# Expert stage with tokens stationary and split f16 down products, and a new order of the later half

**Trace summary.** One profiled execution on the slowest core, in us unless ns is written; L12 is line 12 of the kernel. 1 busy time (PEld: TensorE's weight loads), 2 busy tenths in 40 slices (PEclk: granted clock), 3 DMA queues, 4 the chain that ended last, 5 costly groups with the idle time before them and its releaser, 6 DMA issues.

```text
span 439.8 us, 8237 instructions; the slowest of 8 cores (432.5 to 439.8 us)
## 1 busy us (share of the span) xinstructions
PE 413.6 (94%) x3329; PEld 222.2 (51%) x3329; DVE 329.0 (75%) x455; ACT 241.7 (55%) x293; POOL 49.9 (11%) x99
## 2 busy tenths in 40 slices
PE   3999999898999989999999998899999999999996
PEld 1445444334555534444444443335556477777773
DVE  3486289869778989989999778884278569888843
ACT  4545363346899941177764566468999254343210
POOL 9331000000000002313215300000000000000000
PEclk9889999989899999999999999989999999888999
DMA  7976979986558350536146233000364994989310
GB/s 217 298 250 168 230 178 231 222 255 188 195 153 279 147 192 26 113 80 178 31 82 207 64 95 108 1 1 3 99 192 130 311 355 143 288 290 309 133 38 24
DMA packets 44678, 71.49 MB, mean 163 GB/s; under 512 B 4297, under 2 KB 16586, under 8 KB 44514
## 3 DMA queue, kind: packets, MB, share of 16 engines
q1 hardware_dynamic: 44066, 69.92, 54.8%
q10 hardware_dynamic: 576, 1.05, 0.7%
HBM read 57.22 MB, written 1.05 MB: 132 GB/s over the span
## 4 chain that ended last, share of the span: by engine, by line
PE 77%; ACT 8%; DMA 5%; DVE 5%; issue 3%; SPq 1%; POOL 0%; DVEq 0%; ACTq 0%
PE banks L556 13%; PE banks L558 13%; PE banks L557 13%; PE banks L858 7%; PE banks L672 5%; PE banks L697 5%; PE banks L725 5%; ACT probs L1014 4%; PE banks L792 3%; PE banks L730 3%; DMA k_stack<-stage 3%; PE banks L810 2%; ACT raw L992 2%; DMA raw<-in_w1T 2%; DVE maxima L1140 1%
## 5 line engine op out<-in xcount | busy, mean ns | idle before, releaser
L1140 DVE TENSOR_REDUCE maxima<-banks 128x2 f32<-128x1024 f32 x64 | 74.5, 1216 | 5.8 <-PE banks L672 5.8
L1014 ACT ACTIVATE probs<-banks 128x1024 f32<-128x1024 f32 x64 | 61.8, 1026 | 4.0 <-PE banks L697 3.5
L966 ACT ACTIVATE stage<-banks,qkv_bias 128x512 f16<-128x512 f32 x32 | 22.0, 688 | 67.5 <-PE banks L558 64.1
L672 PE MATMUL banks<-k_stack,q_stack 97*128 97x512 f16 x128 | 34.1, 393 | 7.6 <-DVE maxima L1140 3.7
L1380 DVE SCALAR_TENSOR_TENSOR stage<-banks,qkv_bias,stage 128x512 f16<-128x512 f32 x32 | 23.8, 747 | 22.6 <-ACT stage L966 22.6
L697 PEld LDWEIGHTS banks<-q_stack,k_stack 99*128 99x128 f16 x384 | 25.5, 99 | 27.4 <-ACT probs L1014 18.7
L556 PE MATMUL banks<-ctx_hl,w_hi 128*128 128x512 f16 x96 | 37.7, 392 | 0.5 <-issue 0.5
L558 PE MATMUL banks<-ctx_hl,w_lo 128*128 128x512 f16 x96 | 37.8, 393 | 0.0
L557 PE MATMUL banks<-ctx_hl,w_hi 128*128 128x512 f16 x96 | 37.6, 391 | 0.0
L697 PE MATMUL banks<-q_stack,k_stack 99*128 99x128 f16 (+1 forms) x384 | 35.9, 240 | 1.7 <-ACT probs L1014 1.0
L725 PE MATMUL banks<-probs,v 128*32 128x128 f32 (+1 forms) x768 | 35.3, 318 | 0.0
(11 more groups left out here) (201 smaller groups left out, 902.4 us busy)
## 6 DMA issues: line engine op xcount, KB each, us to landing
raw<-in_gu SPq DMA_DIRECT2D x10, 1024.0 KB, 5.6
k_stack<-stage SPq DMA_DIRECT2D x72, 128.0 KB, 3.7
raw<-in_w1T SPq DMA_DIRECT2D x6, 1024.0 KB, 6.1
raw<-in_w2T SPq DMA_DIRECT2D x6, 1024.0 KB, 7.4
v<-in_gu SPq DMA_DIRECT2D x6, 1024.0 KB, 12.4
raw<-in_w SPq DMA_DIRECT2D x5, 1024.0 KB, 5.8
k_stack<-in_dw SPq DMA_DIRECT2D x5, 1024.0 KB, 7.4
q_stack<-stage SPq DMA_DIRECT2D x24, 128.0 KB, 4.2
```

The lines of the kernel that those rows point to most:

```text
L672: mm = nc.tensor.matmul(pairs[MAX_PAIR[st]][:, i, :], q_stack[0:ROWS_MAX, h, P * t:P * t + P], k_stack[0:ROWS_MAX, h, S * c:S * c + S], st ...
L966: nc.scalar.activation(stage[:, j % STAGES, 0, :], bank[pair_bank(st)], ACT.Identity, bias=bias)\
L1014: nc.scalar.activation(probs[:, i_st % 2, 2 * j:2 * j + 2, :], pairs[j][:, :, :], ACT.Exp, scale=SCALE).then_inc(exp_done.sem, 1)
L1140: nc.vector.tensor_reduce(maxima[:, g, 2 * j:2 * j + 2, t:t + 1].rearrange("p h o -> p (h o)"), pairs[MAX_PAIR[st]][:, :, :], AX, ALU.max) ...
```

**Starting point.**

- median of 3 runs: 432.07 us (429.36 to 440.35)
- profiled execution: 439.8 us span, slowest of 8 cores (432.5 to 439.8)
- TensorE matmul busy: 413.6 us, 94%
- VectorE busy: 329.0 us, 75%
- ScalarE busy: 241.7 us, 55%
- GpSimd busy: 49.9 us, 11%
- transfers: 71.49 MB, mean 163 GB/s

**Task.**

```python
topk_weights = take_along_axis(routing_weights, router_indices)      # 2 of 8 experts
gate_up = x @ gate_up_proj[e] + gate_up_proj_bias[e]                 # 512 -> 1024
gate = minimum(gate_up[..., ::2], 7.0)
up = clip(gate_up[..., 1::2], -7.0, 7.0)
inter = (up + 1.0) * gate * sigmoid(1.702 * gate)
down = inter @ down_proj[e] + down_proj_bias[e]                      # 512 -> 512
out[token] += topk_weight * down
```

**Modification.** In the expert stage the tokens become stationary and the weights move, 512 columns at a time; gate and up come out with tokens on the partitions. Their biases, as high and low f16 rows, are added by one matmul with rows that select the expert. The routing weight is multiplied into the intermediate, which is then transposed on TensorE and kept as f16 parts; the down weights are split into f16 parts too, and all experts' down products and their bias gather in one PSUM bank, added to the residual once. The list of steps now has the expert stage step by step, and the later part of layer 0 and all of layer 1 are ordered anew.

```diff
-            def gate_up(e):
-                b = 2 * (e % 2)
...
-                    for f in range(GC):
-                        cols = slice(MI * u + P * f, MI * u + P * f + P)
-                        mm = product(bank[b + u][:, P * f:P * f + P],
-                                     lambda k: gu_buf[e % 4][:, 0, k, cols], lambda k: gu_buf[e % 4][:, 1, k, cols],
-                                     lambda k: ex_hi(k), lambda k: ex_lo(k))
-                    mm.then_inc(done, 1)
+            def gate_up(e, u):
...
+                nc.tensor.matmul(bank[b], chosen[:, P * e:P * e + P], gub_hl[:, MI * u:MI * u + MI], start=True, stop=False)
+                after(pe, gulo_made, f"{'gu'[u]}{e}")
+                cols = slice(MI * u, MI * u + MI)
+                weights = gu_buf[e % 4]
+                for k in range(KC):
+                    nc.tensor.matmul(bank[b], ex_hi(k), weights[:, 0, k, cols], start=False, stop=False)
+                    nc.tensor.matmul(bank[b], ex_hi(k), weights[:, 1, k, cols], start=False, stop=False)
+                    mm = nc.tensor.matmul(bank[b], ex_lo(k), weights[:, 0, k, cols], start=False, stop=(k == KC - 1))
+                mm.then_inc((gate_done, up_done)[u], 1)
...
+            def transpose_inter(e):
...
+                for k in range(GC):
+                    mm = nc.tensor.matmul(bank[4 + e % 2][:, P * k:P * k + P], inter[e % 2][:, P * k:P * k + P], ident[:, :],
+                                          is_transpose=True, start=True, stop=True)
...
             def down(e):
...
-                weights = chunked(slot(f"d{e}"))
                 for k in range(GC):
-                    mm = nc.tensor.matmul(bank[4 + e % 2], inter[e % 2][:, P * k:P * k + P], weights[:, k, :],
-                                          start=(k == 0), stop=(k == GC - 1))
+                    cols = slice(P * k, P * k + P)
+                    nc.tensor.matmul(bank[7], interT[n][:, 0, cols], w_high[:, k, :], start=False, stop=False)
+                    nc.tensor.matmul(bank[7], interT[n][:, 0, cols], w_low[:, k, :], start=False, stop=False)
+                    mm = nc.tensor.matmul(bank[7], interT[n][:, 1, cols], w_high[:, k, :],
+                                          start=False, stop=(e == E - 1 and k == GC - 1))
...
-            def accumulate(e):
-                dve.wait_ge(down_done, e + 1)
-                dve.wait_ge(acc_made, e + 1)
-                nc.vector.scalar_tensor_tensor(xres[:, 0, :], bank[4 + e % 2], cws[:, e:e + 1], xres[:, 0, :],
-                                               ALU.mult, ALU.add).then_inc(acc_made, 1)
+            def clip_gate(e):
...
+                nc.vector.tensor_scalar(gate[e % 2], bank[2 * (e % 2)], LIMIT * WS, None, ALU.min).then_inc(gate_made, 1)
+            def clip_up(e):
...
+                nc.vector.tensor_scalar(up[e % 2], bank[2 * (e % 2) + 1], (LIMIT + 1.0) * WS, (1.0 - LIMIT) * WS,
+                                        ALU.min, ALU.max).then_inc(up_made, 1)
+            def weigh(e):
...
+                nc.vector.scalar_tensor_tensor(inter[e % 2], up[e % 2], cw[:, e:e + 1], gate[e % 2], ALU.mult, ALU.mult)\
+                    .then_inc(inter_made, 1)
+            def inter_lo(e):
...
+                nc.vector.tensor_tensor(interT[e % 2][:, 1, :], bank[4 + e % 2], interT[e % 2][:, 0, :], ALU.subtract)\
+                    .then_inc(ilo_made, 1)
```

The start of the new list of the stage:

```diff
-    P.1.0 N.1.3.2 W.1.3.3 P.1.1 O.1.0 s.normE.0 O.1.1 n.normE.0 N.1.3.3 O.1.2 load.u2 load.d0 exlo inputs O.1.3
-    gateup experts
+    P.1.0 gbias load.d1 O.1.0 load.g2 P.1.1 s.normE.0 N.1.3.2 N.1.3.3 n.normE.0 split.d0 O.1.1 exlo split.u2 O.1.2
+    inputs split.d1 O.1.3 Gg.0 split.g2 exbias gate.0 split.g4 up.0 glu.0 load.d2 mix.0 Gg.1 gate.1 split.d2 Gu.0
+    gate.2 Gg.2 glu.1 T.0 load.g4 Gu.1 split.u3 load.g3 split.g3 up.1 Gu.2 load.u3 split.u4 up.2 mix.1 load.u4
```

More of the change, by code:

```diff
@@ L104 @@
 LAYER0_ATTENTION = """
[L105 to L109, removed]
@@ L110 @@
-    s.norm2.2 n.norm2.1 K.1.2.2 K.1.0.2 O.0.3 C.0.1 R.0.0 n.norm2.2 K.1.1.2 s.norm2.3 U.0.0 n.norm2.3 K.1.3.0 C.0.2
-    R.0.1 K.1.3.1 C.0.3 A.0.0
+    S.0.0.0 means bo.0 tern.0 load.t0 S.0.0.1 load.t1 load.t2 W.0.0.0 S.0.0.2 maskrow W.0.0.1 tern.1 S.0.0.3 load.t3
+    rows.0.2 W.0.0.2 S.0.1.0 tern.2 W.0.0.3 N.0.0 load.t4 S.0.1.1 W.0.1.0 S.0.1.2 load.x1 W.0.1.1 tern.3 S.0.1.3
+    load.t5 W.0.1.2 rows.0.3 S.0.2.0 tern.4 W.0.1.3 N.0.1 S.0.2.1 load.t6 W.0.2.0 S.0.2.2 W.0.2.1 S.0.2.3 tern.5
+    W.0.2.2 S.0.3.0 W.0.2.3 S.0.3.1 N.0.2 W.0.3.0 tern.6 S.0.3.2 W.0.3.1 tern.7 N.0.3.0 load.t7 N.0.3.1 S.0.3.3
@@ L112 @@
+    N.0.3.2 w.K1 W.0.3.2 W.0.3.3 P.0.0 O.0.0 P.0.1 s.norm2.0 load.K1 O.0.1 N.0.3.3 late.0 n.norm2.0 O.0.2 s.norm2.1
+    C.0.0 s.norm2.2 K.1.0.2 n.norm2.1 K.1.2.2 O.0.3 C.0.1 K.1.2.0 R.0.0 s.norm2.3 K.1.3.0 U.0.0 n.norm2.2 R.0.1
+    C.0.2 K.1.1.2 n.norm2.3 K.1.3.1 C.0.3 A.0.0
 """
 LAYER0_NET = """
-    U.0.1 K.1.1.0 load.V1 Z.0.0 R.0.2 K.1.2.1 R.0.3 A.0.1 U.0.2 b2 Z.0.1 K.1.0.1 G.0.0 bias.1 U.0.3 A.0.2 Z.0.2
-    G.0.1 A.0.3 K.1.1.1 K.1.3.2 Z.0.3 G.0.2 s.norm1.0 w.V1 s.norm1.1 s.norm1.2 G.0.3 n.norm1.0 s.norm1.3 n.norm1.1
@@ L117 @@
-    n.norm1.2 n.norm1.3 load.Q1 load.O1 w.Q1 K.1.0.0 V.1.3.1 X.1.0 X.1.1 mask X.1.2 X.1.3 V.1.2.0 late.1 Q.1.0 w.O1
-    Q.1.3
+    U.0.1 R.0.2 K.1.1.0 Z.0.0 b2 K.1.2.1 A.0.1 U.0.2 Z.0.1 load.V1 R.0.3 mask K.1.3.2 bias.1 K.1.0.1 G.0.0 load.Q1
+    A.0.2 U.0.3 Z.0.2 G.0.1 A.0.3 Z.0.3 K.1.1.1 s.norm1.0 G.0.2 s.norm1.1 n.norm1.0 w.V1 load.O1 s.norm1.2 n.norm1.1
+    G.0.3 s.norm1.3 n.norm1.2 w.Q1 n.norm1.3 V.1.3.1 late.1 V.1.2.0 X.1.0 X.1.1 X.1.2 load.g1 X.1.3 K.1.0.0 bo.1
+    Q.1.0 w.O1 Q.1.3 Q.1.1
@@ L127 @@
-    M.1.3.3.1 M.1.3.3.0 E.1.3.3.1 E.1.3.3.0 M.1.1.1.0 rows.1.1 V.1.1.0 S.1.0.0 V.1.3.0 S.1.0.1 W.1.0.0 rows.1.2
-    load.u1 S.1.0.2 W.1.0.1 load.g0 S.1.0.3 W.1.0.2 S.1.1.0 W.1.0.3 L.1.3 S.1.1.1 split.g1 W.1.1.0 S.1.1.2 W.1.1.1
-    load.u0 S.1.1.3 rows.1.3 split.u1 W.1.1.2 S.1.2.0 W.1.1.3
+    M.1.0.3.1 M.1.0.0.0 M.1.0.1.0 E.1.0.3.1 Q.1.2 E.1.0.0.0 V.1.3.2 M.1.0.3.0 M.1.1.3.1 E.1.0.1.0 E.1.0.3.0 V.1.2.1
+    M.1.0.2.0 M.1.0.2.1 M.1.2.1.1 E.1.0.2.0 V.1.1.1 M.1.2.1.0 E.1.0.2.1 E.1.0.1.1 E.1.0.0.1 M.1.1.1.1 M.1.0.1.1
@@ L130 @@
+    M.1.2.0.1 M.1.2.0.0 V.1.2.2 M.1.1.0.1 M.1.0.0.1 M.1.2.3.1 V.1.0.0 E.1.3.0.1 M.1.1.3.0 M.1.2.2.1 load.u1
+    M.1.3.0.1 M.1.3.2.1 V.1.0.1 E.1.3.2.1 M.1.1.0.0 E.1.3.1.1 M.1.3.1.1 M.1.1.2.0 M.1.2.2.0 M.1.3.0.0 E.1.3.0.0
+    M.1.3.1.0 E.1.3.1.0 M.1.1.2.1 V.1.3.0 L.1.0 M.1.3.2.0 rows.1.0 E.1.3.2.0 M.1.2.3.0 E.1.3.3.1 M.1.3.3.1 V.1.0.2
+    E.1.3.3.0 M.1.3.3.0 M.1.1.1.0 V.1.1.2 L.1.3 S.1.0.0 V.1.1.0 S.1.0.1 W.1.0.0 S.1.0.2 W.1.0.1 S.1.0.3 W.1.0.2
 """
 LAYER1_ATTENTION = """
-    S.1.2.1 split.g0 W.1.2.0 S.1.2.2 W.1.2.1 S.1.2.3 W.1.2.2 split.u0 load.g2 S.1.3.0 W.1.2.3 S.1.3.1 N.1.3.0
@@ L134 @@
-    W.1.3.0 S.1.3.2 W.1.3.1 S.1.3.3 W.1.3.2 N.1.3.1
+    S.1.1.0 rows.1.1 W.1.0.3 rows.1.2 S.1.1.1 rows.1.3 W.1.1.0 split.g1 load.g0 N.1.0 S.1.1.2 W.1.1.1 S.1.1.3
+    split.u1 W.1.1.2 load.u0 S.1.2.0 load.u2 W.1.1.3 load.d0 S.1.2.1 W.1.2.0 split.g0 S.1.2.2 W.1.2.1 S.1.2.3 N.1.1
+    W.1.2.2 split.u0 S.1.3.0 N.1.2 W.1.2.3 N.1.3.0 N.1.3.1 S.1.3.1 W.1.3.0 S.1.3.2 W.1.3.1 S.1.3.3 W.1.3.2 W.1.3.3
 """
 EXPERTS = """
-    P.1.0 N.1.3.2 W.1.3.3 P.1.1 O.1.0 s.normE.0 O.1.1 n.normE.0 N.1.3.3 O.1.2 load.u2 load.d0 exlo inputs O.1.3
@@ L139 @@
-    gateup experts
+    P.1.0 gbias load.d1 O.1.0 load.g2 P.1.1 s.normE.0 N.1.3.2 N.1.3.3 n.normE.0 split.d0 O.1.1 exlo split.u2 O.1.2
+    inputs split.d1 O.1.3 Gg.0 split.g2 exbias gate.0 split.g4 up.0 glu.0 load.d2 mix.0 Gg.1 gate.1 split.d2 Gu.0
+    gate.2 Gg.2 glu.1 T.0 load.g4 Gu.1 split.u3 load.g3 split.g3 up.1 Gu.2 load.u3 split.u4 up.2 mix.1 load.u4
+    split.g5 D.0 glu.2 Gu.3 mix.2 gate.3 split.u5 Gg.3 up.3 T.1 load.g5 Gg.4 gate.4 up.4 Gu.4 mix.3 load.u5 mix.4
+    glu.3 split.d4 split.d3 T.2 Gg.5 glu.4 D.1 gate.5 split.d5 T.3 up.5 Gu.5 D.2 split.g6 T.4 mix.5 glu.5 split.u6
@@ L140 @@
+    D.3 gate.6 load.d3 split.d6 split.g7 up.6 glu.6 mix.6 load.d4 load.d5 split.u7 gate.7 load.u6 Gg.6 load.g6
+    load.d6 T.5 glu.7 Gu.6 up.7 D.4 load.g7 load.u7 mix.7 Gg.7 T.6 load.d7 split.d7 Gu.7 out D.5 T.7 final D.6 D.7
 """
@@ L147, in schedule @@
         steps.append(step)
-        if step[0] == "W" and step[2:] in [(g, SC - 1) for g in range(NG - 1)]:
-            steps.append(("N", *step[1:3], None))
     return steps
@@ L159 @@
 LOADS = ["c0", "V0"] + [st[1] for st in STEPS if st[0] == "load" and st[1][0] != "x"]
-EXPERT_LOADS = [f"{k}{e}" for e in range(E) for k in "gud"]
+LAST_VALUES = STEPS.index(("W", 1, NG - 1, SC - 1))
+LATE_LOADS = [st[1] for st in STEPS[LAST_VALUES:] if st[0] == "load"]
+SPLITS = [st[1] for st in STEPS if st[0] == "split"]
 W_SLOT = {"K0": 0, "O0": 0, "Q1": 0, "V0": 1, "K1": 1, "O1": 1, "Q0": 2, "V1": 2}
@@ L247, in program @@
         sb(n, [P, NT], F32) for n in ("gsum", "grms", "gmax", "gclip", "grec", "gmul", "gback"))
[L248 removed]
```

(188 more changed lines are left out.)

63 lines of the change are left out of this document (32 added, 31 removed).

**Outcome.** The kernel now needs 0.57% more time.

| | before | after |
|---|---|---|
| median of 20 runs each | 431.7 us | 435.35 us |
| ratio of the times, 95% interval | | 1.0057 (1.0031 to 1.0084) |
| execution with the profile | 439.8 us span | 433.6 us span (435.15 us) |
| TensorE matmul busy | 413.6 us | 403.6 us |
| VectorE busy | 329.0 us | 337.3 us |

The change made the kernel 0.6% slower, some 2.5 us; 8 us less had been forecast. The ratio leaves out executions over 1.5% above the fastest of their kernel, 2 of 20 before and 8 of 20 after. The one execution of the kernel before that had been profiled then was among its slowest, 440.35 us against a median of 432: its span is no measure of this kernel, and the two spans in the table must not be subtracted.

What follows compares the result with a forecast made beforehand. TensorE was taken to bound the kernel where the change acts. The expert stage's 8 us plus 2 for the new order minus 2 of waiting gave 8 us off 432: 424 us, between 416 and 432.

Steps and rivals of the forecast that it cites:

- 8 us less: Whole kernel: 8 us off 432, from 8 for the expert stage, 2 for the new order, minus 2 of waiting.
- an old expert at 9.8 us: Expert stage before: TensorE never pauses, 9.8 us per expert, including 96 matmuls at 0.07 us and 4.27 us of down product.
- new matmuls at 0.22 us: Expert stage after: 38 matmuls of 512 columns per expert, 0.22 us each, priced by the same kernel's output projection.
- 78.7 us for the old stage: TensorE in the old expert stage, from the first expert matmul at 357.62 us to the last result at 436.36.
- 8.8 us per expert: New expert stage on TensorE: 38 x 0.22 + 0.44 = 8.8 us, about 1.0 us less per expert.
- VectorE fast enough until late, with 2 us of waiting near the end: Expert stage: VectorE needs 9.6 us per expert where TensorE wants 8.8, but starts splits some 10 us ahead.
- The new order: Later half, ahead of the experts: reordered steps touch idle time of a few microseconds; given 2 us less.
- Long matmuls held at 0.81: Expert stage rival: granted clock stays 0.81, 10.9 us per expert, about 440 us; slower by over 2% got 0.09.

**Why the prediction was wrong.**

**The main cause.** The new expert stage streams no fewer columns through TensorE in any amount that matters, so at full clock it isn't shorter. From its first matmul to its last addition the old stage takes 72.84 us and the new one 74.30 us, the same on all eight cores of one execution each: 1.46 us longer, where 8 us less had been forecast. Averaged over all cores instead of taking the slowest, 22 executions of the kernel before give 426.8 us and 12 of the kernel after 428.15 us; the difference, 1.3 us, is about that of the stage. In these two sets the slowest core differs by 1.4 us too (432.4 against 433.8 us). The 2.5 us of the result come from setting the same 12 against 18 other executions of the kernel before, with a mean of 431.3 us; why that set is 1.1 us shorter than the 22 isn't shown, and the result's own interval (0.3% to 0.8%) reaches down to 1.4 us.

**The step that failed: an old expert at 9.8 us, with 128-column matmuls at 0.07 us and a down product at 4.27 us, set against new matmuls at 0.22 us.** The old prices were read where the granted clock was 0.81, the new one where it was 1.00. A second trace of the unchanged kernel, with the clock at 1.00 in this stage, has 0.056 us and 3.49 us. One expert in full, at full clock:

| | before | after |
|---|---|---|
| gate and up | 96 x 0.056 = 5.36 us | 24 x 0.216 = 5.18 us |
| their bias | on VectorE | 2 x (0.216 + 0.20) = 0.83 us |
| transposes | | 0.44 us |
| down | 3.49 us | 12 x 0.216 = 2.59 us |
| sum | 8.85 us | 9.04 us |

Four 128-column matmuls are one of 512: turning the roles of tokens and weights around saves 0.18 us per expert. The f16 down product saves 0.90 us, and the transposes and the bias matmuls cost 1.27 us. Eight experts come out 1.5 us longer.

The forecast had 78.7 us for the old stage and 8 x 8.8 = 70.4 us for the new one. The measured 72.84 and 74.30 us miss these by 5.9 and 3.9 us. The 5.9 us are the clock, not work, and are all that a misreading (below) left of its 8.7 us. The 3.9 us are two terms: 2.0 us of bias matmuls priced too low (below), and 1.9 us that stand in the stage outside the eight experts, 1.05 us for the product of the down biases and 0.7 us for the closing addition above all. An old stage read from one end to the other is not the same sum as eight times one new expert.

The 78.7 us were also misread, by luck in the direction that made the forecast better. The list of the chain leaves out its shortest pieces; the same trace in a narrow window has

```profile
345.54 0.32 PE banks L769
345.86 0.32 PE banks L772
...
355.78 0.06 PE banks L556
...
357.57 0.06 PE banks L558
```

The matmul at 357.62 us that was taken for the first of the stage is the first at the lower clock: 0.07 us behind a row of 0.06. On this core the stage took 81.5 us (355.62 to the end of the last addition at 437.11), 8.7 us more than in the second trace. The trace that was read had the full-clock price in it, in the 2 us before that row. The Trainium skill, page TensorE: Matmul & The Clock Gate, section Wait — 56ns, not 53.3ns?, gives 55.6 ns for 128 and 215.7 ns for 512 columns of back-to-back matmuls at full clock; both traces agree, with 0.056 and 0.216 us.

**The new matmuls were priced slightly low.** 8.8 us per expert was forecast, 9.05 was measured. The bias matmul has 64 rows in its stationary operand; it and the matmul behind it take 0.32 us instead of 0.22, 0.2 us for each gate or up. The 0.22 us had been taken from the old kernel's output projection, whose bias matmul has 64 rows too: L769 and L772 above take 0.32 us each. With the bias matmuls cut into four this cost came four times as often, and the stage took 85.93 us; 11.5 of the added 11.6 us are these switches and the few nanoseconds by which four short matmuls exceed a long one.

**VectorE fast enough until late, with 2 us of waiting near the end: it was fast enough to the end.** After the change TensorE doesn't idle in the stage at all, and VectorE is busy for 64 of the 74.3 us. But the margin is small: with the biases left out, 6.7 us less for TensorE, the stage fell only from 74.3 to 72.3 us on average, and TensorE waited 1.5 to 4 us at one down product for VectorE, which was late because down weights had come late: their transfer took 10.6 to 13.1 us and had itself waited for a buffer that VectorE frees. Even a form with far fewer columns would have met this limit some 2 us further on, an estimate from that run.

**The new order: 2 us less was the forecast.** No run has the old stage in the new order, so this term stays open. With the new stage the new order is worth about 0.6% against the old one (ratios of 1.0052 and 1.0116 to the kernel before, both with the bias transfer early; averaged over all cores 428.9 and 431.8 us). The late transfer of the biases, 10.7 us in the slowest core's chain, was a tempting cause and isn't shown to be one: issued some 20 us earlier, the kernel had a ratio of 1.0052 (1.0001 to 1.0103) instead of 1.0057.

**Long matmuls held at 0.81, the way named for a slower outcome: didn't happen.** After the change all cores of the profiled execution ran the stage at 1.00. The kernel came out slower for another reason.

**What to carry to other kernels.**

Price every term of a sum at one clock: before two matmul times are compared, look at the granted clock of the windows they come from, and at whether the profiled execution's time is near the median. Give both sides of a difference the same ends. Count the columns that move through TensorE; which operand is stationary doesn't change their number, and a form that needs transposes or bias matmuls has to earn them elsewhere. Where VectorE is at nine tenths beside a full TensorE, taking work from TensorE alone brings only a part: here 2.0 of 6.7 us.

**What the runs showed of the hardware that was not expected.**

- The same program had, in the same stage, a granted clock of 0.81 for 45 to 54 us on every core in one execution, and 1.00 throughout in another; the stage took 80.1 to 81.5 us and 72.84 us. The Trainium skill, page TensorE: Matmul & The Clock Gate, section Seeing it yourself, describes this third level (1.95 GHz) and advises to budget it for all-core kernels. The first trace agrees; the second, of the same kernel, with all eight cores at 1.00, doesn't, so neither level may be taken for granted.
- Changing between a stationary operand of 64 rows and one of 128 costs 0.10 us each way (0.16 against 0.056 us at 128 columns, 0.32 against 0.216 at 512); in the timeline the weight load doesn't run ahead there. The Trainium skill, page TensorE: Matmul & The Clock Gate, section Step-by-step: what each phase is for, says that loads are pulled ahead when the row groups don't conflict or the load goes to the background buffer. Here loads of 128 rows ran ahead under matmuls of 128 rows, and those at the change didn't; which of the two conditions fails there is open, as no run varied the rows alone.
- With the new stage behind the old order of steps, TensorE idled 1.7 us ahead of the stage on all eight cores. On four of them its 512-column matmuls then took 0.43 us, half speed, the lower of the two clocks, which cost about as much again (eight matmuls, about 0.2 us more each); on the other four the same gap left the clock at 1.00.
